# Indices of empty expert slots in a mixture-of-experts gather: the first row, or an index beyond the table

### What does this kernel compute?

```python
CAP = 256                                   # E = 32, K = 4, D = 512, H = 256
flat = cond(x, side, ...).reshape(T, D)     # T = 2048 (written for both halves)
scores = sigmoid(flat @ gate_w.T)
topk_idx, topk_w = route_tokens(scores, bias_corr)     # 4 experts of a token
e_flat = topk_idx.reshape(-1)
oh = one_hot(e_flat, E)
pos = take_along_axis(cumsum(oh, axis=0) - 1, e_flat[:, None], axis=1)[:, 0]
tok = repeat(arange(T), K)
valid = pos < CAP
xe = zeros((E, CAP, D)).at[e_flat, pos].set(flat[tok], mode='drop')
h = relu2(einsum('ecd,ehd->ech', xe, up_w))
ye = einsum('ech,edh->ecd', h, down_w)
gathered = where(valid[:, None], ye[e_flat, minimum(pos, CAP - 1)], 0.0) * topk_w.reshape(-1)[:, None]
routed = gathered.reshape(T, K, D).sum(axis=1)
x = x + routed + relu2(flat @ shared_up_w.T) @ shared_down_w.T
```

### Which lines change?

Before, an empty slot (its value in the table is 0) was given index 0 for the gather, so that row 0 of the table was read for it. Now it is given 2 x 2048 - 1, beyond the table; the gather has a bound of 2047 and drops a row whose index is above it, and the slot keeps what it held. The 256 columns of `flat_or_gathered` that nothing has written before the first gathers are set to zero once. The scatter's indices stay as they were.

```diff
                 after(link(dve.tensor_scalar(tzero, tval, 0.0, None, ALU.is_equal)))
-                link(dve.tensor_scalar(tgat[:, :], tval, 1.0, 0.0, ALU.subtract, ALU.max))
+                after(link(dve.scalar_tensor_tensor(out=tgat[:, :], in0=tzero, scalar=float(2 * NTOK), in1=tval,
+                                                    op0=ALU.mult, op1=ALU.add)))
+                after(link(dve.tensor_scalar(tgat[:, :], tgat[:, :], 1, None, ALU.subtract)))
...
             seq(pl.tensor_tensor(low[:, :], low8[:, 0, :], low8[:, 1, :], ALU.add))
+            seq(pl.memset(pool[:, 2 * NC * T:], 0.0))
             pl.sem_inc(s_cst, 1)
...
                 for h in range(NS):
                     pl.indirect_dma_start(xe[:, u, h, :], None, rows[:, :],
-                                          bass.IndirectOffsetOnAxis(ap=gi[:, u % 2, h:h + 1], axis=0)).then_inc(s_xg[u], 16)
+                                          bass.IndirectOffsetOnAxis(ap=gi[:, u % 2, h:h + 1], axis=0),
+                                          bounds_check=NTOK - 1, oob_is_err=False).then_inc(s_xg[u], 16)
```

### What did one profiled run look like?

The page is one execution under the profiler, slowest core; times in us unless marked ns, Lnnn a source line. Parts: engine busy times, 40 slices in busy tenths (PEclk is TensorE's granted clock), DMA queues, the critical chain, the costliest instruction groups (busy, mean ns, idle before and its releaser), DMA issues.

```text
span 697.3 us, 8073 instructions
## 1 busy us (share of the span) xinstructions
PE 466.5 (67%) x2428; PEld 388.9 (56%) x2428; DVE 489.0 (70%) x703; ACT 328.6 (47%) x504; POOL 412.8 (59%) x344
## 2 busy tenths in 40 slices
PE   0033666182994669759999966887678776968750
PEld 0022454061773448646887865877678666957740
DVE  6999999999999999995735754454544445535410
ACT  5233363352545328243335755555566456645530
POOL 8665676358456657444344576666666567647642
PEclk9995788695897889979999999898888988989995
DMA  7020302121300224001926997899988998887644
GB/s 231 15 90 31 106 16 90 39 98 60 124 17 30 95 85 142 0 4 62 333 66 189 272 244 200 190 238 227 259 200 220 241 223 199 212 221 152 96 61 61
DMA packets 37371, 94.80 MB, mean 136 GB/s; under 512 B 5024, under 2 KB 5152, under 8 KB 37344
## 3 DMA queue, kind: packets, MB, share of 16 engines
q0 software_dynamic: 14464, 34.87, 27.3%
q1 hardware_dynamic: 20288, 55.33, 23.0%
q10 hardware_dynamic: 2592, 4.28, 1.6%
HBM read 68.51 MB, written 25.95 MB: 135 GB/s over the span
## 4 chain that ended last, share of the span: by engine, by line
DVE 37%; DMA 20%; issue 19%; POOL 12%; PE 8%; POOLq 1%; SPq 0%; ACT 0%; DVEq 0%; ACTq 0%
DMA out_rows<-y,scatter_index 16%; POOL out_rows L1236 6%; DVE work L833 5%; DVE work L775 4%; DVE work L832 4%; POOL flat_or_gathered L1225 4%; DVE work L854 3%; DVE work L853 3%; DMA flat_or_gathered<-token_rows,gather_index 3%; DVE work L870 3%; PE bank L345 2%; PE bank L347 2%; PE bank L346 2%; DVE work L851 2%; DVE work L793 2%
## 5 line engine op out<-in xcount | busy, mean ns | idle before, releaser
L1236 POOL DMA_INDIRECT out_rows<-y,scatter_index x64 | 108.9, 1701 | 40.3 <-POOL scatter_index L1212 17.2
L1225 POOL DMA_INDIRECT flat_or_gathered<-token_rows,gather_index x64 | 69.6, 1087 | 36.9 <-POOL gather_index L1212 26.8
L463 PE MATMUL bank<-ident,flat_or_gathered 128*128 128x128 f32 x256 | 41.9, 317 | 60.8 <-DMA flat_or_gathered<-token_rows,gather_index 60.6
L345 PE MATMUL bank<-shared_down,h_hi 128*128 128x512 f32 x128 | 55.3, 432 | 35.8 <-POOL h_lo L1118 35.8
L1043 DVE TENSOR_TENSOR parts<-work,parts 128x1024 fp32r<-128x1024 f32 x32 | 39.3, 1228 | 54.2 <-ACT parts L664 54.2
L1118 POOL TENSOR_TENSOR h_lo<-h_square,h_hi 128x512 fp32r<-128x512 f32 x32 | 48.9, 1538 | 45.5 <-ACT h_hi L616 45.5
L463 PEld LDWEIGHTS bank<-ident,flat_or_gathered 128*128 128x128 f32 x256 | 34.6, 164 | 70.8 <-issue 59.7
L345 PE MATMUL bank<-parts,shared_up 128*128 128x512 f32 x128 | 55.1, 431 | 20.7 <-ACT rows_out L645 16.3
L1101 POOL TENSOR_TENSOR work<-work 128x512 f32<-128x512 f32 x16 | 25.2, 1574 | 60.9 <-DVE work L856 60.9
L703 ACT ACTIVATE y<-bank,slot_weight 128x512 f32<-128x512 f32 x64 | 43.7, 689 | 32.8 <-PE bank L347 20.2
L345 PE MATMUL bank<-parts,gate_hi 128*32 128x512 f32 x16 | 8.7, 542 | 74.8 <-POOL parts L1113 63.5
(11 more groups left out here) (182 smaller groups left out, 1601.7 us busy)
## 6 DMA issues: line engine op xcount, KB each, us to landing
work<-upT SPq DMA_DIRECT2D x32, 512.0 KB, 6.7
work<-downT SPq DMA_DIRECT2D x32, 512.0 KB, 5.7
work<-kT SPq DMA_DIRECT2D x16, 256.0 KB, 3.5
work<-xT SPq DMA_DIRECT2D x16, 256.0 KB, 3.5
token_rows<-rows_out ACTq DMA_DIRECT2D x16, 256.0 KB, 2.0
y<-xrow SPq DMA_DIRECT2D x16, 256.0 KB, 4.6
out_rows<-y SPq DMA_DIRECT2D x16, 256.0 KB, 4.0
y<-sdownT SPq DMA_DIRECT2D x4, 512.0 KB, 5.3
```

The source lines that it names most:

```text
L345: pe.matmul(dst, lhs[0], rhs[0], start=first, stop=False)
L463: ins = pe.transpose(tbank[n][:, o:o + P], xe[:, u, h, c * P:(c + 1) * P], ident[:, :])
L1225: pl.indirect_dma_start(xe[:, u, h, :], None, rows[:, :], bass.IndirectOffsetOnAxis(ap=gi[:, u % 2, h:h + 1], axis=0)).then_inc(s_xg[u], 16)
L1236: pl.indirect_dma_start(out[:, :], bass.IndirectOffsetOnAxis(ap=si[:, u % 2, h:h + 1], axis=0), yb[:, 2 * (u % 2) + h, :], None, compute_o ...
```

### How long did it take before?

| | before |
|---|---|
| median of 3 runs | 701.19 us (691.82 to 707.57) |
| the profiled execution, span | 697.3 us |
| busy: PE / DVE / ACT / POOL | 466.5 / 489.0 / 328.6 / 412.8 us |
| queue of the gathers and scatters (q0) | 14464 packets, 34.87 MB, 27.3% of 16 engines' span |
| gather, scatter: median from issue to landing | 6.0 us, 6.0 us |

### Faster or slower?

New time over old: 1.0205, so slower.

| | before | changed |
|---|---|---|
| median | 698.39 us (691.82 to 707.57, 4 runs) | 707.22 us (706.71 to 708.76, 4 runs) |
| ratio, 95% interval | | 1.0205 (1.0149 to 1.0261) |
| the profiled execution, span | 697.3 us | 705.1 us |
| bytes on the queue of the gathers and scatters (q0) | 34.87 MB | 22.18 MB |
| from the second scatter of expert 0 to that of expert 31 | 295.9 us | 305.0 us |

The changed kernel is slower by about 2% (1.5 to 2.6%), though it moves 12.69 MB less. All 64 gathers together read 8192 rows of 2176 bytes, 17.83 MB, so 71% of the rows are dropped. The last line shows where the time is lost: the expert loop is 9.1 us longer, and the profiled span 7.8 us.

A forecast was written before the change was run, and what follows sets the result against it. GpSimd, waiting for scatters to land, was taken to bound the expert loop; 0.5 us saved in each of 28 turns made 14 us, so 687 us, with added operations under 1 us. Likeliest was 688 us, between 670 and 704.

The forecast's parts named there:

- What sets the pace: Expert loop, last 300 us: GpSimd sets the pace; a turn takes 9.58 us, 6.41 of them the scatter's landing.
- What is taken away: Gathers in the expert loop: row transfers of empty slots go, assumed 30 to 60% of slots; no row shows how many.
- DMA engines busy for 0.92 of a stretch: DMA engines' busy share in the loop, falling to 0.54 in the stretch with no gathers and no weight loads.
- The step that failed: Expert loop: fewer gather bytes save 0.5 us a turn, a third of 1.55 us, over 28 turns 14 us.
- the 1.55 us: Part of a scatter's landing put down to contention, shared by weight loads and gathers; without them landing takes 4.86 us.
- The landing of 6.41 us: Scatter's landing in the turn from 470.75 to 480.33 us, set against 4.86 us without gathers and weight loads.
- The slower side: GpSimd's checked gather issue at 2.0 us instead of 0.98: 1.0 us more a turn, about 728 us; over 2% slower: 0.07.
- The bound of 8.52 us for a turn: GpSimd's floor for a turn, 5.35 + 3.17 us: at most 1.06 us saved, about 30 us over 28 turns.

### Why was the prediction wrong?

**What sets the pace: right.** The prediction said that GpSimd bounds the expert loop: a turn goes from one second scatter to the next and lasts until the scatters have landed, or until GpSimd's own issues are done if they end later. In 15 of 21 turns before and 18 of 21 changed the landing came last. From the second scatter of the first expert to that of the last it is 295.9 us before and 305.0 us changed, which is the whole loss; a turn grew by 0.50 us, the landing by 0.42 us of it. With the weight loads left out of the changed kernel the landing fell to 5.3 us and the kernel to 674.8 us, and there GpSimd's issues ended last in 19 of 21 turns.

**What is taken away: more than assumed, and it did not help.** The prediction assumed 30 to 60% empty slots. The bytes say 71% (12.69 of 17.83 MB). The DMA engines have 42 us less to do each, and the kernel is 9 us slower. DMA engines busy for 0.92 of a stretch were not the limit: the limit was when the scatter's packets were done.

**The step that failed:** "Gathers are about a quarter of the bytes moved per turn and half of them go; I give them a third of the 1.55 us, 0.5 us a turn: 28 x 0.5 = 14 us". It took contention for a cost that shrinks with the bytes, and the rest of the transfers for fixed in time. The landing did not fall by 0.5 us; over experts 3 to 23 it rose from 6.31 to 6.73 us. (It did lose 0.66 us at its start, where a scatter's first packet now moves 0.26 us behind the issue and not 0.92; the packets' own stretch grew by 1.08 us. The landing of 6.41 us from which the prediction took its 1.55 us had 1.48 us ahead of its first packet, in which each DMA engine spent 1.1 us on weight loads and 0.4 us on gathers.) Gathers land sooner (6.6 to 4.4 us), the engines behind them fall into another order, and the weight loads, which wait for buffers that those engines free, go out inside the scatter's landing: 38 of 42 in the first 3.5 us behind the second scatter, where it was 16 of 42. Load packets beside a scatter's packets doubled, from 1.05 to 2.02 us for each DMA engine; together with those ahead of its first packet they went from 1.7 to 2.0 us, so it is mostly their place that changed.

**The main cause of the measured outcome** is therefore that weight loads now travel beside nearly every scatter that GpSimd waits for. With both loads of an expert held back until the scatters ahead of them had landed, and nothing else altered, the changed kernel took 682.7 us and not 707.2; the load packets beside a scatter went from 2.02 to 0.20 us and the landing to 5.44 us. With the rows moved again and the bounds check kept, it took 697.8 us, as before (ratio 1.0055, 0.9996 to 1.0114). TensorE's clock is not the cause: the granted clock between 460 and 600 us was 0.87 before and 0.83 changed, but 0.90 in a run of the changed kernel in which only the first load of each expert was held back, and that took 708.9 us.

How the 16 DMA engines share their time between the two transfers is not shown. The Trainium skill, "DMA: Bandwidth & Descriptors", section "Queues, rings and completion order", says that each engine goes round between its queues and takes a whole packet from one before it turns to the next; a packet there holds several descriptors and is not one of the profile's packets. No run here shows where such a packet ends. The time of a single one of the profile's packets doesn't tell either: a scatter packet of 2048 bytes took 0.234 us in the mean between 420 and 600 us before and 0.258 us changed, but 0.260 us with all weight loads left out.

**The slower side was named, with the wrong cause.** The prediction's way to a slower kernel was a longer issue of each checked gather, 2.0 us where it took 0.98. Over the whole kernel one gather issue takes 1.10 us in the mean where it took 1.09, about 1 us for all 64; an expert's second gather, the one of 0.98 us, takes 1.05 us in the median where it took 0.99.

**The bound of 8.52 us for a turn** (GpSimd's own issues alone, read from one turn) held in the mean and not for every turn: without loads the kernel with all rows had 8.85 us in the mean and single turns of 8.25 us.

**What stays open.** Why the sooner gathers lead to just this order is argued, not shown. ScalarE's wait for a free result buffer went from 2.2 to 32.6 us between 420 and 620 us and looked like the tie; with result buffers for four experts the wait was gone and the kernel still took 711.8 us. And whether dropping costs anything where no loads run can't be told from 674.8 against 672.1 us. What it gains once the loads are out of the way can: with both loads held, the kernel took 695.3 us with all rows and 682.7 us without the dropped ones. With all rows the hold by itself gained nothing (ratio 1.0004, 0.9959 to 1.0049): the held loads were still on their way at the next scatter, whose first packet then moved 1.56 us behind its issue.

### What carries over to other kernels?

Where one wait sets the pace, ask what travels during that wait, and what decides when the others set out; bytes saved elsewhere may only move a transfer into it. Tie a prefetch that has slack to an event just behind the critical transfer rather than to "as soon as the buffer is free", and check that it is through before the next critical transfer starts: here the hold was worth 24 us where the dropped rows had left room for the loads, and nothing where they had not. After a change that frees bandwidth and makes a kernel slower, compare the times at which transfers are issued within one turn first, and judge the change again once the collision is gone: here it cost 2% alone and gained 12 us with the hold.

### What did the runs show of the hardware?

- A row that the bounds check drops keeps its place among the packets: 14464 packets on the queue in both kernels, 2921 of them now 8 bytes for a pair of dropped rows, 9 ns in the median, where a packet of two gathered rows (4352 bytes) takes 168 ns.
- The bounds check costs GpSimd's issue of a gather of 128 rows some 0.07 us: the second gather of an expert takes 0.99 us in the median in the four kernels without it and 1.05 to 1.06 us in the six with it, all rows moved or not. In the mean of all 64 it is 15 ns of 1.09 us between the two kernels.
- Nothing of two accumulating scatters of 128 rows moves in the 1.9 us between their issues; all packets follow the second issue, and with no weight loads they have landed 5.2 to 5.3 us after it began.
- The first of these packets moves 0.26 to 0.27 us behind the second issue where no weight loads run, but up to 2.6 us behind it where loads of 512 KB from another queue are on their way (1.56 us in the mean with all rows and both loads held).
